# Retention layer: the block-diagonal copy of the states moves from ScalarE to GpSimd

**Trace summary.** How to read it: one execution, slowest core, us unless ns; L and a number is a source line. 1 busy time by engine, 2 the same in 40 slices (tenths; PEclk the granted TensorE clock), 3 DMA queues, 4 the chain that set the end, 5 groups by cost and what they waited for, 6 DMA issues and landing times.

```text
span 203.7 us, 6808 instructions
## 1 busy us (share of the span) xinstructions
PE 175.2 (86%) x2659; PEld 128.0 (63%) x2659; DVE 167.5 (82%) x425; ACT 139.4 (68%) x354; POOL 85.0 (42%) x137
## 2 busy tenths in 40 slices
PE   0189999999997999999999999999996878887550
PEld 0155784866774787877768777867685766554330
DVE  2696686698589599779889997989997999968694
ACT  2287777988972297998929982946687188695530
POOL 2200706438450200650366535429622578474740
PEclk9999999999999999999999999999999999999995
DMA  5995081848308007014022259341268716485314
GB/s 158 347 283 191 5 281 49 193 123 86 106 5 206 3 0 101 12 21 85 3 55 55 52 134 250 37 94 63 55 54 267 122 28 209 87 227 98 110 45 161
DMA packets 42943, 22.72 MB, mean 112 GB/s; under 512 B 28192, under 2 KB 42272, under 8 KB 42912
## 3 DMA queue, kind: packets, MB, share of 16 engines
q1 hardware_dynamic: 42912, 22.29, 45.1%
HBM read 11.27 MB, written 4.19 MB: 76 GB/s over the span
## 4 chain that ended last, share of the span: by engine, by line
PE 58%; DVE 17%; DMA 9%; issue 5%; ACT 5%; POOL 3%; SPq 1%; DVEq 0%; POOLq 0%; ACTq 0%
PE ps L328 18%; PE ps L345 8%; PE ps L429 7%; PE ps L369 6%; PE ps L402 5%; PE ps L443 4%; PE ps L410 3%; DMA x<-x 3%; PE ps L356 2%; DMA x2T<-x2t 2%; DMA wn<-wq 2%; PE ps L383 2%; DMA xT<-xt 2%; DVE x L662 1%; DVE probs L606 1%
## 5 line engine op out<-in xcount | busy, mean ns | idle before, releaser
L328 PE MATMUL ps<-xT,w16T 128*128 128x512 f16 x192 | 46.8, 388 | 1.4 <-DMA xT<-xt 1.1
L606 DVE TENSOR_TENSOR probs<-ps,sq 128x1024 f32<-128x1024 f32 x32 | 38.5, 1218 | 5.3 <-PE ps L369 5.3
L328 PEld LDWEIGHTS ps<-xT,w16T 128*128 128x128 f16 x192 | 18.1, 100 | 20.9 <-issue 3.6
L1205 POOL TENSOR_TENSOR res<-f,x 128x512 f32<-128x512 f32 x13 | 17.7, 1369 | 14.5 <-DVE f L691 14.5
L345 PE MATMUL ps<-w16T,xT 128*128 128x256 f16 x192 | 23.4, 273 | 0.0
L345 PEld LDWEIGHTS ps<-w16T,xT 128*128 128x128 f16 x192 | 18.6, 99 | 3.6 <-DVE x L662 0.2
L1200 POOL TENSOR_TENSOR f<-f,rows_f 128x512 f32<-128x512 f32 x13 | 16.8, 1298 | 7.9 <-DVE f L686 7.9
L1039 ACT ACTIVATE yn<-y,gbias,gscale 128x512 f32<-128x512 f32 x14 | 11.0, 809 | 11.6 <-POOL gbias L1189 11.6
L369 PE MATMUL ps<-qT,kT 32*128 32x128 f32 x512 | 18.8, 283 | 0.0
L402 PE MATMUL ps<-probs,v 128*32 128x128 f32 x512 | 17.3, 275 | 0.7 <-issue 0.7
L1161 POOL TENSOR_SCALAR ve<-sqr 128x4 f32<-128x4 f32 x7 | 1.4, 194 | 38.5 <-ACT unread L980 38.4
(11 more groups left out here) (150 smaller groups left out, 391.9 us busy)
## 6 DMA issues: line engine op xcount, KB each, us to landing
x<-x SPq DMA_DIRECT2D x8, 512.0 KB, 4.9
xs<-x SPq DMA_DIRECT2D x7, 512.0 KB, 3.7
res_out<-res SPq DMA_DIRECT2D x7, 512.0 KB, 4.2
xs<-x SPq DMA_DIRECT2D x2, 256.0 KB, 3.1
dq<-decay_q SPq DMA_DIRECT2D x1, 512.0 KB, 6.1
dk<-decay_k SPq DMA_DIRECT2D x1, 512.0 KB, 6.9
res_out<-res SPq DMA_DIRECT2D x4, 128.0 KB, 1.8
wn<-wq SPq DMA_DIRECT2D x1, 256.0 KB, 4.6
```

The lines of the kernel that those rows point to most:

```text
L328: mm = pe.matmul(ps[:, n, :], w16T[m][:, pw, k, chunk(g)], xT[b % 2][:, px, :, k, :], start=(k == 0 and i == 0), stop=(k == KC - 1 and i = ...
L606: dve.tensor_tensor(probs[c][:, :, :, :], ps[:, 0:HG, at:at + D].rearrange("p h (g t) -> p h g t", g=KC), causal.rearrange("p (a e t) -> p ...
L1205: pool.tensor_tensor(res[b % 2][:, two(half), :], f[:, two(half), :], x1[b % 3][:, two(half), :], ALU.add).then_inc(res_ok, 1)
```

**Starting point.**

- time, median of 3 runs: 205.81 us (205.52 to 206.53)
- the profiled execution: its time, its span: 205.72 us, 203.7 us
- busy: TensorE, VectorE, ScalarE, GpSimd: 175.2, 167.5, 139.4, 85.0 us
- the four copies of `widen_states`, 8 times (line 1019): 11.1 us busy, mean 347 ns of one
- chain that ended last: TensorE 58%, VectorE 17%, DMA 9%, ScalarE 5%, GpSimd 3%

**Computes.**

```python
gammas = 1.0 - exp(linspace(log(1/32), log(1/512), 8))
def step(S, qkv_t):                       # S: B x 8 heads x 32 x 32
    S = g * S + k_t[..., :, None] * v_t[..., None, :]
    y_t = einsum('bhde,bhd->bhe', S, q_t)
    return (S, y_t)
# attention(x): q, k, v = x @ Wq.T, x @ Wk.T, x @ Wv.T; scan over the tokens;
#   mean and variance over (tokens, 32 channels) of a head; * gn_weight + gn_bias; @ Wo.T
x = x + attention(layernorm(x))
x = x + clip((layernorm(x) @ sign(weights).T) * scale + bias, -100, 100)
```

**Patch.**

`widen_states(b)` leaves ScalarE's list. GpSimd gets one of the same name: it multiplies the states, repeated for the four heads, with `same_head` (a 128 x 128 matrix of ones in the diagonal blocks, loaded with the constants) and so writes all 128 x 768 elements, zeros too. The clearing of `wide_state` at the start goes. In GpSimd's list the eight calls are spread out; ScalarE's list is otherwise the same.

```diff
--- before.py
+++ after.py
@@ -1008,17 +1008,6 @@
...
-            def widen_states(b):
-
-                if b == 0:
-                    act.wait_ge(const_ok, 4)
-                act.wait_ge(state_sb, (NT - 1) * (b + 1))
-                need(act, y_ps, 2 * b)
-                for h in range(HG):
-                    rows = slice(h * DH, (h + 1) * DH)
-                    ins = act.copy(wide_state[rows, :, :, rows], state[rows, :, :, :])
-                ins.then_inc(wide_sb, 1)
-
...
@@ -1124,25 +1113,25 @@
...
-            second_copy_xh(1); squares_x(2); output_high(); copy_v(1, 0); sums_x(3); copy_xh(2); widen_states(0)
+            second_copy_xh(1); squares_x(2); output_high(); copy_v(1, 0); sums_x(3); copy_xh(2); 
...
-            copy_xh(3); squares_x(4); sums_x(5); widen_states(1); squares_x(5); norm_y(0, 0); copy_v(2, 0)
+            copy_xh(3); squares_x(4); sums_x(5); squares_x(5); norm_y(0, 0); copy_v(2, 0)
...
-            copy_y(1, 1); copy_v(2, 1); copy_ktok(2, 1); widen_states(2); copy_v(3, 0); norm_y(1, 0); norm_y(1, 1)
+            copy_y(1, 1); copy_v(2, 1); copy_ktok(2, 1); copy_v(3, 0); norm_y(1, 0); norm_y(1, 1)
...
-            copy_ktok(3, 1); squares_x1(0, 0); squares_x(6); widen_states(3); squares_x1(0, 1); sums_x(7)
+            copy_ktok(3, 1); squares_x1(0, 0); squares_x(6); squares_x1(0, 1); sums_x(7)
...
-            squares_x1(1, 0); squares_x1(1, 1); squares_x(7); copy_xh(6); widen_states(4); copy_y(4, 0)
+            squares_x1(1, 0); squares_x1(1, 1); squares_x(7); copy_xh(6); copy_y(4, 0)
...
-            widen_states(5); high_y(4, 0); squares_x1(3, 0); copy_v(6, 1); norm_y(4, 1); copy_ktok(6, 0)
-            copy_y(5, 0); high_y(4, 1); copy_ktok(6, 1); squares_x1(3, 1); copy_y(5, 1); widen_states(6)
+            high_y(4, 0); squares_x1(3, 0); copy_v(6, 1); norm_y(4, 1); copy_ktok(6, 0)
+            copy_y(5, 0); high_y(4, 1); copy_ktok(6, 1); squares_x1(3, 1); copy_y(5, 1); 
...
-            widen_states(7); squares_x1(5, 0); squares_x1(5, 1); copy_y(7, 0); high_y(6, 1); norm2(5, 0)
+            squares_x1(5, 0); squares_x1(5, 1); copy_y(7, 0); high_y(6, 1); norm2(5, 0)
...
@@ -1188,6 +1177,18 @@
                 pool.wait_ge(affine, 5 * b + 4)
                 pool.tensor_tensor(gbias[:, :], gn_cols[:, 1, :], gms[:, :], ALU.subtract).then_inc(affine, 1)
 
+            def widen_states(b):
+
+                pool.wait_ge(state_sb, (NT - 1) * (b + 1))
+                need(pool, y_ps, 2 * b)
+                if b == 0:
+                    pool.wait_ge(squares_in, 16)
+                pool.tensor_tensor(wide_state[:, :, :, :].rearrange("p c g (h e) -> p (c g) h e", h=HG),
+                                   state[:, :, :, :].rearrange("p c g (a e) -> p (c g) a e", a=1).broadcast_to(
+                                       [P, (NT - 1) * KC, HG, DH]),
+                                   same_head.rearrange("p (a h e) -> p a h e", a=1, h=HG).broadcast_to(
+                                       [P, (NT - 1) * KC, HG, DH]), ALU.mult).then_inc(wide_sb, 1)
+
             def deviation2(b):
                 pool.wait_ge(ve2_ok, b + 1)
                 need(pool, xn2_ok, 2 * b)
@@ -1225,20 +1226,19 @@
             pool.memset(neg_half[:, :], -0.5).then_inc(const_ok, 1)
             pool.memset(ones[:, :], 1.0).then_inc(const_ok, 1)
             pool.memset(reach[:, :], 0.0).then_inc(const_ok, 1)
-            pool.memset(wide_state[:, :, :, :], 0.0).then_inc(const_ok, 1)
             pool.wait_ge(const_ok, 1)
             pool.wait_ge(first_ve, 2)
             pool.tensor_tensor(rs1[:, :], ve1[:, :], neg_half[:, :], ALU.pow).then_inc(rs1_ok, 1)
             pool.wait_ge(first_xn, NT)
             mean1(1)
             deviation1(1); mean1(2); norm1(1, 0); norm1(1, 1); deviation1(2); norm1(2, 0); norm1(2, 1); mean1(3)
-            deviation1(3); norm1(3, 0); norm1(3, 1); mean1(4); deviation1(4); norm1(4, 0); norm1(4, 1); mean1(5)
-            gn_affine(0); deviation1(5); mean1(6); norm1(5, 0); norm1(5, 1); gn_affine(1); deviation1(6)
-            norm1(6, 0); deviation2(0); gn_affine(2); mean1(7); norm1(6, 1); deviation1(7); deviation2(1)
+            widen_states(0); deviation1(3); norm1(3, 0); norm1(3, 1); mean1(4); deviation1(4); norm1(4, 0); widen_states(1); norm1(4, 1); mean1(5)
+            gn_affine(0); deviation1(5); mean1(6); norm1(5, 0); norm1(5, 1); widen_states(2); gn_affine(1); widen_states(3); deviation1(6)
+            norm1(6, 0); deviation2(0); gn_affine(2); mean1(7); norm1(6, 1); deviation1(7); widen_states(4); deviation2(1)
             add_bias(0, 0); gn_affine(3); norm1(7, 0); add_bias(0, 1); add_x1(0, 0); norm1(7, 1); deviation2(2)
-            add_x1(0, 1); gn_affine(4); add_bias(1, 0); add_x1(1, 0); add_bias(1, 1); add_x1(1, 1); add_bias(2, 0)
-            deviation2(3); add_bias(2, 1); gn_affine(5); add_x1(2, 0); add_x1(2, 1); deviation2(4); add_bias(3, 0)
-            gn_affine(6); add_bias(3, 1); add_x1(3, 0); add_x1(3, 1); add_bias(4, 0); deviation2(5); add_x1(4, 0)
+            add_x1(0, 1); gn_affine(4); add_bias(1, 0); widen_states(5); add_x1(1, 0); add_bias(1, 1); add_x1(1, 1); add_bias(2, 0)
+            widen_states(6); deviation2(3); add_bias(2, 1); gn_affine(5); add_x1(2, 0); add_x1(2, 1); deviation2(4); add_bias(3, 0)
+            gn_affine(6); add_bias(3, 1); add_x1(3, 0); widen_states(7); add_x1(3, 1); add_bias(4, 0); deviation2(5); add_x1(4, 0)
             add_bias(4, 1); add_x1(4, 1); last_deviation_y(); deviation2(6); add_bias(5, 0); add_bias(5, 1)
             last_deviation(0); add_x1(5, 0); add_x1(5, 1); last_deviation(1); add_bias(6, 0); add_x1(6, 1)
             last_bias(1)
```

**Outcome.** The kernel now needs 3.3% more time.

| | before | with the change |
|---|---|---|
| time, median | 205.67 us | 212.30 us (211.45 to 212.85) |
| ratio | | 1.0326, 95% interval 1.0257 to 1.0394 |
| span of the profiled execution | 203.7 us | 210.2 us |
| busy: TensorE, VectorE, ScalarE, GpSimd | 175.2, 167.5, 139.4, 85.0 us | 174.0, 176.5, 128.7, 99.0 us |

What follows compares the result with a forecast made beforehand. TensorE was taken to bound the kernel from about 17 to 150 us. Terms: +1.95 multiplication, -0.15 swallowed ScalarE wait, nothing for freed time, +1.8 us; 0.1 off for late slack. Predicted 207.5 us, range 205.9 to 209.3.

Steps and rivals of the forecast that it cites:

- Seven of the eight should cost TensorE nothing: GpSimd's multiplications except the second: no TensorE loss claimed, since GpSimd has room there and the wide copy precedes its reader.
- The multiplication takes 1.95 us: One GpSimd multiplication of 768 elements, scaled from additions of 512 elements at 1,298 ns each: 1.95 us.
- The second one delays the squares, the sums, the normalisation and the transposing DMA of batch 4, 1.8 us: Multiplication between batch 4's normalisation halves: later ScalarE squares of batch 5; TensorE's DMA wait grows 1.1 to about 2.9 us.
- Nothing for the 11.1 us that ScalarE saves: ScalarE time freed elsewhere, 11.1 us: counted as no gain, since ScalarE idles at most of those places.
- The other way out: Later stage, VectorE nearly full, absorbs the stall; freed ScalarE time shortens last batches' waits some 0.8 us, ending at 205.0 us.

**Why the prediction was wrong.**

The forecast was 207.5 us (205.9 to 209.3) and "slower" at 0.72; the kernel took 212.3 us. The direction was right, the size was a quarter of the truth.

**The main cause.** While GpSimd multiplies, 1.81 us at a time, a VectorE instruction of the five kinds below, all with their operands in SBUF only, gets its work done only when GpSimd has about ended: the low part of x, begun 1.34 us before the end of the multiplication, took 1.20 us longer than by itself. Six of the eight multiplications held one, and in five of them, for sequences ("batches") 0, 3, 5, 6 and 7, TensorE was soon to need it: the low part of x (1.22 us by itself, 2.42 beside the multiplication), the squared deviation of the group norm (0.16 and 1.53), a two-element mean (0.16 and 1.58), the group norm's variance sum (0.16 and 1.73) and a clip (0.42 and 2.07). TensorE fell behind there by 0.96, 1.10, 0.86, 1.36 and 1.58 us, 5.9 us of the 8.1 us that it lost in all; about 1.4 us came back in shorter DMAs. That is the main part of the 3.3% (6.7 us) by which the kernel became slower. VectorE's busy time rose by 9.0 us, with the same number of instructions.

That it is the presence of the multiplication, and not the handing over, was shown by adding it with an unread product to the kernel before: 4.7% slower (4.0 to 5.4), with the same steps in the trace. That for three of the five it is the access and not the time taken was shown by a fill of zeros of the same 1.80 us: the instructions with two inputs beside it ran at their usual 0.16 and 1.22 us, and these three steps vanished, while the mean and the clip, with one input, were held by the fill too and cost TensorE 0.77 and 1.59 us. That these five are most of the loss was shown by giving GpSimd only them: 5.8 us of steps in the trace, 2.1% slower (1.0 to 3.1), against 0.6% (0.2 to 1.0) for the other three alone.

The page "SBUF — State Buffer" of the Trainium skill, section "Who interferes with whom", states that VectorE and GpSimd share a pair of ports which is locked for one of them at a time, and that a VectorE instruction with two SBUF inputs contends with a GpSimd instruction that reads SBUF, and not with one that only writes it. The traces agree: ends equal to 0.01 us beside the multiplication (145.70 and 145.71), 0.16 us beside the fill. It also states that tensor-scalar instructions can enter modes that take both ports, and that whoever issues first then keeps the pair for its whole instruction; here the clip lasted 2.05 us beside the fill and not 0.42. One trace reading departs from the second statement, and the measurement decides: beside GpSimd's power of four elements, 1.04 us long and with its inputs in SBUF, the squared deviation took its usual 0.16 us.

**Step by step.**

- "Seven of the eight should cost TensorE nothing." This is the step that failed. GpSimd did have room, and the copies did come in time, as argued; what was left out is what a GpSimd instruction does to VectorE. Only one of the seven, that of batch 2, cost nothing, though it held a squared deviation as well (1.15 us). Five held a VectorE instruction that TensorE was waiting for. The seventh, batch 4, pushed GpSimd's deviation back by the length of the multiplication; VectorE's next mean had to wait 0.48 us for it, then lasted 1.12 us beside a GpSimd addition instead of 0.16, and TensorE lost 1.03 us.
- The trace before had shown it. At 156.86 the same squared deviation, 0.16 us at other places, took 1.19 us beside a GpSimd addition, and ended with it:

```profile
156.78 1.26 POOL L1200 TENSOR_TENSOR f<-f,rows_f 128x512 f32<-128x512 f32 x1 [4.12 <-DVE f L686]
156.86 1.19 DVE L641 TENSOR_TENSOR gdev<-gdev 128x2 f32<-128x2 f32 x1
```

  Its group's mean, 330 ns over eight, is twice that of its neighbour of the same size (161 ns), and at 165.83 a two-element mean took 1.23 us. The longest beside the shortest of a group shows this.
- "The multiplication takes 1.95 us." It took 1.81; the estimate from additions of 512 elements was 8% high.
- "The second one delays the squares, the sums, the normalisation and the transposing DMA of batch 4, 1.8 us." The chain was as told up to the DMA: the issue of the load moved from 60.45 to 62.51 us. The last link was not: TensorE's wait for the DMA was to grow from 1.1 to 2.9 us and grew to 1.37, since TensorE had already lost 0.72 us earlier, waiting for ScalarE's copy of v behind the late squares. With only this one copy made by GpSimd, TensorE fell behind by 1.12 us in the trace, and the kernel was 1.1% slower (0.2 to 2.0); waits of 0.1 to 0.3 us on the way absorbed the rest of the 1.8. In the change the lag there grew by 1.17 us, on top of 0.96 us brought along from batch 0.
- "Nothing for the 11.1 us that ScalarE saves." This may have been too little: with the multiplications added and the copies left on ScalarE besides, the kernel was 4.7% slower (4.0 to 5.4) against 3.3% (2.6 to 3.9) for the change, and TensorE's lag in the trace grew by 7.5 us against 6.7. Nothing isolates the copies from the rest, so this stays open.
- The other way out, that the later stage absorbs the stall and freed ScalarE time shortens the last waits, was wrong in that TensorE lost another 2.9 us at batches 6 and 7. About 1.4 us did come back behind batch 6, in two DMAs that took less time; why they did is not shown.

**What to carry to other kernels.**

Work moved to GpSimd is not paid for by GpSimd's idle time alone: each VectorE instruction beside it that has two SBUF inputs, or is an SBUF-only tensor-scalar, can be held for the rest of GpSimd's instruction (0.16 us became 1.7 in a chain of tiny statistics), while those that read PSUM kept their 0.68 and 1.21 us. Before moving anything, compare the shortest and the longest instance of each small VectorE group; a spread of 0.16 to 1.19 us was here the sign that the two engines already meet. Cutting the instruction into six reduced what the holding cost (5.9 us to 0.2) but lengthened the work, 1.8 us to 2.5, for what stands behind it in GpSimd's list, and the kernel was no faster: 3.9% over the kernel before, against 3.3%.

**What the runs showed of the hardware that was not expected.**

- A two-element tensor-scalar from SBUF to SBUF (nm, 0.16 us) is held as a long one is: 1.58 us beside the multiplication. The same operation on one element was not: 0.15 us at 194.67, beside a GpSimd addition that ran from 194.43 to 195.69.
- Not every GpSimd instruction that reads SBUF holds one with two SBUF inputs. Beside GpSimd's power of four elements per partition the squared deviation took its usual 0.16 us (timeline after):

```profile
103.31 1.04 POOL L1153 TENSOR_TENSOR rs<-ve,neg_half 128x4 f32<-128x4 f32 x1
...
103.88 0.16 DVE L641 TENSOR_TENSOR gdev<-gdev 128x2 f32<-128x2 f32 x1
```

- GpSimd is held in turn. The addition at 172.36 us took 1.66 us and not 1.27, where it began beside VectorE's low part of y, an instruction with two SBUF inputs; before the change the like addition had taken 1.65.
- The start scatters more than was assumed. TensorE's first score matmuls began between 21.0 and 24.0 us in the eight traces, whose loads and matmuls are alike up to there; the first loads took different times (one weight 4.6 us before the change and 6.2 with it). This is as large as many differences worth measuring, so traces are to be compared by how a lag grows and not by where a stage begins.
- Near the end, where TensorE is kept busy with matmuls nobody reads, the granted clock still fell in one trace, that with GpSimd's one copy for batch 1: it was 0.66 of full speed from 192 to 196 us, and 0.50, the lower level of 1.2 GHz, from 192 to 194. TensorE had been busy 2.18 us from 188 to 192 us there, and 2.92 us in the trace before, where the clock stayed at its upper level. 16 matmuls took 3.06 us on the chain there, and 1.76 before.
